# GpSimd's weight splits held back behind given heads' probabilities, in a two-layer transformer kernel

## The chip, the cores and the metric

The kernel runs on the eight cores of one Trainium2 chip. Every core runs the same program on two of the sixteen batch rows; no core talks to another. The time of an execution is the device time of its slowest core, in microseconds (us). A core has five engines with queues of their own: TensorE (PE, matmuls, with its weight loads as PEld), VectorE (DVE), ScalarE (ACT), GpSimd (POOL) and SyncE (SP, which here issues transfers). They meet only at semaphores: an instruction adds to one when it is done, another engine waits until it has reached a number.

## The reference

The input x has shape 16 x 512 x 128. Two layers follow each other, each of the form "x plus attention of the normalised x, plus a feed-forward network of the normalised x":

```python
xn = _layernorm(x)
x = x + _L0_attn_ref(xn, Q, K, V, W) + _L0_ffn_ref(xn, w_gate, w_up, w_down)
xn = _layernorm(x)
x = x + _L1_attn_ref(xn, Wq, Wv, Wo, bo) + _L1_ffn_ref(xn, router_w, w_gate, w_up, w_down)
```

The attention of layer 0 has 16 causal heads with queries, keys and values of 64 numbers, made by Q, K and V from xn and brought back to 128 by W (the output weights):

```python
q = jnp.einsum('qdh,bcd->bhcq', Q, x) * sq
k = jnp.einsum('qdh,bcd->bhcq', K, x) * sq
v = jnp.einsum('vdh,bcd->bhcv', V, x) * sv
att = jnp.einsum('bhcq,bhCq->bhcC', q, k) / d_query
p = jax.nn.softmax(jnp.where(causal, att, -jnp.inf), axis=-1)
y = jnp.einsum('bhcC,bhCv->bhcv', p, v)
z = jnp.einsum('dvh,bhcv->bcd', W, y) * (math.sqrt(d_embed / d_value) / num_heads)
```

Its feed-forward network has a hidden width of 384 and integer weights that are scaled by 1/127. Layer 1 has rotary attention with 16 heads and a mixture of eight experts.

## The kernel before

Each core keeps its two rows (1024 tokens of 128 numbers) in SBUF. Most matmuls are made from halves in 16-bit floats: a weight or an activation is written as a high half and a low half (the rest), and three products of halves are added. **A split** makes these two halves of a weight: `split` on GpSimd writes the high half with a `tensor_scalar` (L472) and the low half with a `tensor_tensor` that subtracts it from the loaded weight (L474). The list `rest` gives the order: values (`v`), second quarter of queries and keys (`qk1`), third quarter (`qk2`), output weights (`w`), fourth quarter (`qk3`), then the FFN's gate and up weights and its down weights (scaled from integers first, L468 and L469), then layer 1's first weights (`wqv`) and `router`. The first quarter (`qk0`) is split by ScalarE and VectorE. The list `pieces` holds the experts' weights, which GpSimd splits later; each piece waits for `prob_ready` to reach a number in `BEFORE_PIECE`. TensorE waits with `wait_split` by the place of a name in `rest`: for the values in unit 0, for `qk1`, `qk2`, `qk3` at the end of units 0, 2 and 4, for `w` in unit 2, for the FFN's weights from unit 4 on.

Attention of layer 0 runs over 16 units, eight per batch row; a unit is a pair of heads j = 0, 1, and head number g is 2 x unit + j. The engines go through a unit in orders written out by hand. For one head:

- TensorE projects queries and keys together (`project_qk`, L692; in unit 0 apart, L685), and scores them against each other (`scores`, L728 and the causal mask L730) into four blocks of rows, in three banks.
- VectorE takes the negative maximum of each block (`maxima`, four reductions L915 that read PSUM). ScalarE takes the exponentials with their sums into SBUF (L834).
- VectorE inverts the sums (L921) and multiplies the four blocks by them in place, in SBUF (`normalise`, four L925). The last one adds one to `prob_ready`, so `prob_ready` at n means that heads 0 to n - 1 are normalised.
- TensorE turns the blocks (`turn`, ten transposes L746), ScalarE copies them (L845), and TensorE weighs the values (`weigh_values`, L758) and projects the result out (`project_out`, L771). The values come from `project_values` (L706).

The halves of queries and keys come from ScalarE (L825) and VectorE (`qk_low`, L906, from PSUM and the high half) and are then moved between partitions by SyncE: four transfers per head (`move`, L977 and L978), issued one after another; between the heads of two units SyncE also issues the loads of later weights.

On TensorE a unit goes: scores of head 0; output of the unit two back; transposes of the previous unit's head 1; projection of the next unit's head 1; scores of head 1; values weighed for the previous unit; transposes of head 0; projection of head 0 two units on; projection of this unit's values. On VectorE it goes: maxima of head 0, `qk_low`, the addition of an earlier unit's output, `normalise` of head 0, maxima of head 1, `qk_low`, `y_low`, `normalise` of head 1. In between VectorE takes a few small steps of the normalisation statistics of batch row 1 (`STEPS0`: L520 to L547, on 128 x 4 values; the first of them stand ahead of `normalise` of head 0). The normalised row 1 itself is made by GpSimd (`norm0.normalise(pool, 1)`, L570), behind the seven first splits.

Of the kernel before, what the change touches and what calls it, by code (L numbers as in the profile page):

```python
# [27 lines left out]
ALL_BATCH, SEQ, D = 16, 512, 128  # L28
# [5 lines left out]
NPAIR = H // 2  # L34
# [136 lines left out]
def program(nc, c):  # L171

    w, norm0, at0, ffn, at1, experts, beside = (
        c.weights, c.norm0, c.attention0, c.ffn0, c.attention1, c.experts, c.beside)
# [3 lines left out]
    with nc.Block() as block:  # L178
        @block.sync
        def _(sp):  # L180

            w.load_first(sp)
            for u in range(UNITS):
                at0.move(sp, u)
                w.load_later(sp, u)
            experts.store(sp)
# [112 lines left out]
        @block.gpsimd  # L299
        def _(pool):  # L300
            w.constants(pool)
            pool.wait_ge(norm0.lo_done, 1)
            w.split(pool, 0, w.LAYER1)
            norm0.normalise(pool, 1)
            w.split(pool, w.LAYER1, len(w.rest))
            beside.gpsimd(pool)
            w.split_pieces(pool, 2, 8)
            c.norm1.newton(pool, 0)
            c.norm1.normalise(pool, 0)
            w.split_pieces(pool, 8, 12)  # L310
            pool.wait_ge(at0.prob_ready, 27)
            at1.clear(pool)
            at1.gpsimd_first(pool)
            for k in range(NHID):
                ffn.gpsimd_gate(pool, 0, k)
            for k in range(NHID):
                ffn.gpsimd_high(pool, 0, k)
                ffn.low(pool, 0, k)
            at1.gpsimd(pool)

            for u in expert_units[:-1]:
                for k in range(NFH):
                    experts.low(pool, u, k)


class Weights:
# [4 lines left out]
    def __init__(self, nc, c, ctx, layer0):  # L331
        def sb(name, shape, dt=F32):
            return layer0.enter_context(nc.sbuf_tensor(f"loaded_{name}", shape, dt))

        def sem(name):
            return ctx.enter_context(nc.semaphore(f"w_{name}"))

        self.c = c
        self.qk, self.v, self.w = sb("qk", [P, H * 2 * DQ]), sb("v", [P, H * DQ]), sb("w", [P, NPAIR * D])
        self.ffn_int, self.ffn = sb("ffn_int", [P, 2 * HID], I32), sb("ffn", [P, 2 * HID])  # L340
        self.down_int, self.down = sb("down_int", [P, HID], I32), sb("down", [P, HID])
        self.wqv, self.router = sb("wqv", [P, 2, D]), sb("router", [P, E])
        self.moe, self.moe_down = sb("moe", [P, E, 2, FH]), sb("moe_down", [P, E, NFH, D])
        self.x_loaded = [sem(f"x_loaded{b}") for b in range(BATCH)]
        self.loaded = {n: sem(f"{n}_loaded") for n in ("qk0", "qk1", "qk2", "qk3", "v", "w", "ffn", "layer1", "moe0", "moe1",
                                                       "moe2", "moe3", "moe_down0", "moe_down1",
                                                       "constants")}

        self.hi_done, self.first_split = sem("hi_done"), sem("first_split")
        self.pool_hi, self.pool_scaled, self.split_done = sem("pool_hi"), sem("pool_scaled"), sem("split_done")  # L350
        self.piece_hi, self.piece_split = sem("piece_hi"), sem("piece_split")
        self.ident_ready = sem("ident_ready")
        qk = [a[:, :, :].rearrange("p h d -> p (h d)") for a in c.QK]
        self.first = self.qk[:, 0:self.QUARTER], [a[:, 0:self.QUARTER] for a in qk]
        quarters = [slice(n * self.QUARTER, (n + 1) * self.QUARTER) for n in range(4)]
        self.rest = [
            ("v", "v", 16, self.v[:, :], [a[:, :] for a in c.VT]),
            ("qk1", "qk1", 16, self.qk[:, quarters[1]], [a[:, quarters[1]] for a in qk]),
            ("qk2", "qk2", 16, self.qk[:, quarters[2]], [a[:, quarters[2]] for a in qk]),
            ("w", "w", 16, self.w[:, :], [a[:, :, :].rearrange("p h d -> p (h d)") for a in c.W]),  # L360
            ("qk3", "qk3", 16, self.qk[:, quarters[3]], [a[:, quarters[3]] for a in qk]),
            ("ffn", "ffn", 32, self.ffn[:, :], [a[:, 0, :, :].rearrange("p n h -> p (n h)") for a in c.ffn]),
            ("ffn_down", "ffn", 32, self.down[:, :],
             [a[:, 0, :, :].rearrange("p t d -> p (t d)") for a in c.ffn_down]),
            ("wqv", "layer1", 32, self.wqv[:, :, :], [a[:, :, :] for a in c.wqv]),
            ("router", "layer1", 32, self.router[:, :], [a[:, :] for a in c.router])]
        pairs = [slice(e, e + 2) for e in range(0, E, 2)]
        self.pieces = ([(f"moe{e // 2}", self.moe[:, e, :, :], [a[:, e, :, :] for a in c.moe])
                        for e in range(E)] +
                       [(f"moe_down{n // 2}", self.moe_down[:, two, :, :], [a[:, two, :, :] for a in c.moe_down])  # L370
                        for n, two in enumerate(pairs)])


    LAYER1 = 7

    BEFORE_PIECE = (12, 14, 16, 17, 18, 19, 20, 21, 23, 24, 25, 26)

# [84 lines left out]
    def split(self, pool, first, end):  # L462
        for n in range(first, end):
            name, needs, amount, src, (hi, lo) = self.rest[n]
            pool.wait_ge(self.loaded[needs], amount)
            if name == "ffn":

                pool.tensor_scalar(self.ffn[:, :], self.ffn_int[:, :], INT_SCALE, 1.0, ALU.mult, ALU.mult)  # L468
                pool.tensor_scalar(self.down[:, :], self.down_int[:, :], INT_SCALE, 1.0, ALU.mult, ALU.mult  # L469
                                   ).then_inc(self.pool_scaled, 1)  # L470
                pool.wait_ge(self.pool_scaled, 1)
            pool.tensor_scalar(hi, src, 1.0, 1.0, ALU.mult, ALU.mult).then_inc(self.pool_hi, 1)  # L472
            pool.wait_ge(self.pool_hi, n + 1)
            pool.tensor_tensor(lo, src, hi, ALU.subtract).then_inc(self.split_done, 1)  # L474
# [1460 lines left out]
```

## Time and profile before

| what | us |
|---|---|
| median of three runs (lowest to highest) | 406.43 (406.19 to 406.92) |
| the profiled execution, its own time | 407.63 |
| span of its slowest core, core 0 | 405.5 |
| spans of the eight cores | 402.7 to 405.5 |
| busy on core 0: TensorE, VectorE, ScalarE, GpSimd | 368.6, 306.9, 278.9, 144.3 |

The span of a core runs from its first to its last instruction; the execution's time is 2.1 us longer than the longest span. Positions in the trace are counted from the start of the core's span. The granted clock is the share of full speed that TensorE was given, 1.00 for 2.4 GHz and 0.50 for 1.2 GHz; a value between them is a mean over a stretch that had both. TensorE's ends are modelled, so starts are the surer numbers. The output weights, the values and a quarter of queries and keys are 128 partitions with 1024, 1024 and 512 values each.

### The profile page before, as it was taken

Reading aid. Unit: us, or ns where it says so; the run is one execution under the profiler, and the core shown is the slowest. Engines: PE = TensorE matmul, PEld = TensorE weight load, DVE = VectorE, ACT = ScalarE, POOL = GpSimd, SP = SyncE. Lnnn points to the kernel's source line nnn. Section 1 sums busy time; section 2 is a strip of 40 time slices with the busy share of each in tenths; the row PEclk is TensorE's granted clock in tenths of the full one; section 3 lists DMA queues with packets and bytes.
Section 4 is the critical chain, followed back from the end, with each engine's and each line's share of the span. In section 5 each row is a group of like instructions: output and inputs, shape, how many; then the busy total and the mean of one; then the engine's idle time right before and its main releaser. Section 6 shows DMA issues by size and latency. Waiting matters only on the chain.

```text
span 405.5 us, 8443 instructions; the slowest of 8 cores (402.7 to 405.5 us)
## 1 busy us (share of the span) xinstructions
PE 368.6 (91%) x2978; PEld 215.2 (53%) x2978; DVE 306.9 (76%) x735; ACT 278.9 (69%) x637; POOL 144.3 (36%) x183
## 2 busy tenths in 40 slices
PE   4859999999999999986997699899999989999995
PEld 4526667666677667754654334223333325566663
DVE  2587988888887988796769988998787713666665
ACT  1237889999887889865755665667767684556552
POOL 1591040144432373492054167210000003555651
PEclk9786999999999999997999999999999999999999
DMA  4713555554544243232000000000000000000000
GB/s 89 230 40 75 132 130 128 128 127 95 130 102 109 58 115 85 63 73 45 2 1 2 0 2 0 2 0 2 0 2 0 2 0 2 2 0 26 4 2 26
DMA packets 15209, 20.57 MB, mean 51 GB/s; under 512 B 2752, under 2 KB 9152, under 8 KB 15168
## 3 DMA queue, kind: packets, MB, share of 16 engines
q1 hardware_dynamic: 15024, 19.78, 20.4%
q10 hardware_dynamic: 144, 0.26, 0.5%
q8 instruction: 24, 0.39, 0.4%
q14 instruction: 17, 0.14, 0.1%
HBM read 7.71 MB, written 0.52 MB: 20 GB/s over the span
## 4 chain that ended last, share of the span: by engine, by line
PE 68%; DVE 22%; ACT 5%; issue 2%; DMA 1%; DVEq 0%; ACTq 0%
PE psum L1010 11%; PE psum L746 7%; PE psum L728 7%; DVE at_neg_max L1751 7%; PE psum L758 6%; PE psum L1563 6%; PE psum L1537 5%; PE psum L1021 5%; DVE at_prob L925 5%; PE psum L1550 4%; PE psum L692 4%; PE psum L706 3%; ACT at_prob L834 2%; DVE at_neg_max L915 2%; PE psum L771 2%
## 5 line engine op out<-in xcount | busy, mean ns | idle before, releaser
L1751 DVE TENSOR_REDUCE at_neg_max<-psum 128x1 f32<-128x512 f32 x128 | 83.4, 684 | 15.7 <-PE psum L1537 15.6
L834 ACT ACTIVATE at_prob<-psum,at_neg_max 128x512 f32<-128x512 f32 (+3 forms) x128 | 65.8, 527 | 30.6 <-DVE at_neg_max L915 30.6
L1702 ACT ACTIVATE at_probT<-psum 128x1024 f32<-128x1024 f32 x64 | 62.6, 1022 | 28.4 <-PE psum L1550 28.0
L915 DVE TENSOR_REDUCE at_neg_max<-psum 128x1 f32<-128x512 f32 (+3 forms) x128 | 53.9, 481 | 8.7 <-PE psum L730 8.5
L1537 PE MATMUL psum<-keys,qT 128*128 128x512 f16 x128 | 46.8, 384 | 8.4 <-DVE at_neg_max L1751 7.3
L1077 POOL TENSOR_TENSOR hidden_lo<-product,hidden_hi 128x512 f16<-128x512 f32 x33 | 37.6, 1158 | 39.5 <-ACT hidden_hi L1066 39.2
L925 DVE TENSOR_SCALAR at_prob<-at_prob,at_inv_total 128x128 f32<-128x128 f32 (+3 forms) x128 | 49.9, 452 | 1.1
L746 PE MATMUL psum<-ident,at_prob 128*128 128x128 f32 x320 | 42.5, 281 | 7.6 <-DVE at_prob L925 7.4
L728 PE MATMUL psum<-at_key,at_query 128*128 128x128 f16 (+7 forms) x256 | 47.9, 307 | 0.2 <-DVE at_key L901 0.2
L845 ACT ACTIVATE at_probT<-psum 128x512 f32<-128x512 f32 (+3 forms) x128 | 45.9, 464 | 0.2
L746 PEld LDWEIGHTS psum<-ident,at_prob 128*128 128x128 f32 x320 | 35.3, 143 | 10.9 <-DVE at_prob L925 8.2
L1550 PE MATMUL psum<-at_qmT,keys 128*128 128x512 f16 x128 | 37.8, 380 | 2.1 <-ACT at_qmT L1669 1.1
L758 PE MATMUL psum<-at_probT,at_val 128*64 128x512 f32 (+3 forms) x256 | 38.0, 439 | 0.2
L1537 PEld LDWEIGHTS psum<-keys,qT 128*128 128x128 f16 x128 | 11.5, 96 | 48.6 <-DVE at_neg_max L1751 43.9
L1084 DVE TENSOR_TENSOR product<-act_gate,psum 128x512 f32<-128x512 f32 x35 | 24.0, 687 | 13.4 <-PE psum L1010 8.5
L1563 PE MATMUL psum<-at_probT,val 128*32 128x512 f32 x256 | 33.5, 603 | 0.0
L1047 ACT ACTIVATE act_gate<-psum 128x512 f32<-128x512 f32 x32 | 19.1, 597 | 18.8 <-PE psum L1010 18.7
L758 PEld LDWEIGHTS psum<-at_probT,at_val 128*64 128x64 f32 x256 | 17.0, 136 | 21.0 <-issue 16.9
L730 PE MATMUL psum<-causal,identb 128*128 128x128 bf16 x128 | 27.1, 223 | 0.0
L728 PEld LDWEIGHTS psum<-at_key,at_query 128*128 128x128 f16 (+1 forms) x256 | 20.7, 100 | 11.5 <-issue 1.8
L834 ACT ACTIVATION_READ_ACCUMULATOR at_prob<-psum,at_neg_max 128x1 f32 x128 | 26.0, 203 | 0.0
L1106 DVE SCALAR_TENSOR_TENSOR x<-psum,dense_w,x 128x128 f32<-128x128 f32 x64 | 18.0, 343 | 8.5 <-PE psum L1021 8.4
(240 smaller groups left out, 797.7 us busy)
## 6 DMA issues: line engine op xcount, KB each, us to landing
at_key<-at_halves SPq DMA_DIRECT2D x60, 128.0 KB, 2.4
at_query<-at_halves SPq DMA_DIRECT2D x60, 64.0 KB, 2.0
loaded_moe<-in_moe SPq DMA_DIRECT2D x4, 512.0 KB, 4.5
loaded_moe_down<-in_moe_down SPq DMA_DIRECT2D x2, 512.0 KB, 5.2
keys<-in_keys SPq DMA_DIRECT2D x4, 256.0 KB, 3.3
loaded_qk<-in_qk SPq DMA_DIRECT2D x3, 256.0 KB, 7.7
x<-in_L_attn_x SPq DMA_DIRECT2D x2, 256.0 KB, 6.3
loaded_v<-in_v SPq DMA_DIRECT2D x1, 512.0 KB, 4.5
```

Of the source, the lines that this page charges most:

```text
L728: pe.matmul(self.place[i], query[:, i * P:(i + 1) * P], key[:, 0:(i + 1) * P], start=n == 0, stop=False)
L746: mm = pe.transpose(bank[:, at + (i - kb) * P:at + (i - kb + 1) * P], self.prob[j][i][:, kb * P:(kb + 1) * P], self.c.ident[:, :])
L758: mm = pe.matmul(self.mix_bank[j * DQ:(j + 1) * DQ, kb * P:SEQ], self.val[:, kb, j * DQ:(j + 1) * DQ], self.probT[j][kb][:, :], start=kb = ...
L834: op = act.activation(self.prob[j][i][:, :], self.place[i], ACT.Exp, bias=self.neg_max[j][:, i:i + 1], accum_out=self.total[j][:, i:i + 1])
L845: op = act.activation(self.probT[j][kb][:, :], bank[:, at:at + SEQ - kb * P], ACT.Copy)
L915: op = dve.tensor_reduce(self.neg_max[j][:, i:i + 1], self.place[i], AX_X, ALU.max, negate=True)
L925: op = dve.tensor_scalar(prob, prob, self.inv_total[j][:, i:i + 1], None, ALU.mult)
L1537: pe.matmul(self.max_bank[n % 2], self.qT[:, g, t * P:(t + 1) * P], self.c.keys[:, s, 0, :], start=True, stop=True).then_inc(self.max_scor ...
L1550: mm = pe.matmul(self.s_bank[half][:, n * SEQ:(n + 1) * SEQ], self.c.keys[:, s, 1, key * P:(key + 1) * P], self.qmT[group % 2][:, :], star ...
L1563: mm = pe.matmul(self.y_bank[s * STRIP:(s + 1) * STRIP, :], self.val[:, key, g * GH + s, :], self.probT[group % 2][:, s, key, :], start=ke ...
L1702: act.activation(self.probT[group % 2][:, s, 2 * half:2 * half + 2, :].rearrange("p k t -> p (k t)"), self.s_bank[half], ACT.Exp, scale=RO ...
L1751: dve.tensor_reduce(self.neg_max[group % 2][:, t, s:s + 1], self.max_bank[n % 2], AX_X, ALU.max, negate=True).then_inc(self.max_done, 1)
```

## The change

GpSimd's order of splits changes, and five of them get a wait.

- The output weights are split in two halves, `w0` and `w`. They now come ahead of the third quarter, not behind it; the name `w`, which TensorE waits for, is the second half.
- `BEFORE_SPLIT` names what `prob_ready` must have reached ahead of a split: 1 for `w0`, 2 for `w`, 3 for `qk2`, 4 for `qk3`. The FFN's weights wait for 6 ahead of their scaling and for 7 ahead of the first split.
- The normalisation of batch row 1 on GpSimd moves ahead of the FFN's splits, and waits for `prob_ready` at 5.
- The values, `qk1`, the down weights, `wqv` and `router` get no wait of their own.

```diff
@@ gpsimd block @@
             pool.wait_ge(norm0.lo_done, 1)
-            w.split(pool, 0, w.LAYER1)
+            w.split(pool, 0, w.FFN)
+            pool.wait_ge(at0.prob_ready, 5)
             norm0.normalise(pool, 1)
-            w.split(pool, w.LAYER1, len(w.rest))
+            w.split(pool, w.FFN, len(w.rest))
@@ Weights.__init__ @@
+        w = [a[:, :, :].rearrange("p h d -> p (h d)") for a in c.W]
+        halves = [slice(n * NPAIR * D // 2, (n + 1) * NPAIR * D // 2) for n in range(2)]
         self.rest = [
             ("v", "v", 16, self.v[:, :], [a[:, :] for a in c.VT]),
             ("qk1", "qk1", 16, self.qk[:, quarters[1]], [a[:, quarters[1]] for a in qk]),
+            ("w0", "w", 16, self.w[:, halves[0]], [a[:, halves[0]] for a in w]),
+            ("w", "w", 16, self.w[:, halves[1]], [a[:, halves[1]] for a in w]),
             ("qk2", "qk2", 16, self.qk[:, quarters[2]], [a[:, quarters[2]] for a in qk]),
-            ("w", "w", 16, self.w[:, :], [a[:, :, :].rearrange("p h d -> p (h d)") for a in c.W]),
             ("qk3", "qk3", 16, self.qk[:, quarters[3]], [a[:, quarters[3]] for a in qk]),
@@ Weights @@
-    LAYER1 = 7
+    FFN = 6
+
+    BEFORE_SPLIT = {"w0": 1, "w": 2, "qk2": 3, "qk3": 4, "ffn": 6}
@@ split @@
             pool.wait_ge(self.loaded[needs], amount)
+            if name in self.BEFORE_SPLIT:
+                pool.wait_ge(self.c.attention0.prob_ready, self.BEFORE_SPLIT[name])
             if name == "ffn":
...
                 pool.wait_ge(self.pool_scaled, 1)
+                pool.wait_ge(self.c.attention0.prob_ready, self.BEFORE_SPLIT[name] + 1)
```

## Rows read from the trace of the kernel before

**Rows 1.** Windows of core 0: busy (count) by engine, then granted clock, DMA share, GB/s.

```profile
26.00:31.00 5.00, 0.31 (x2) 0.31 (x3) 4.96 (x8) 0.00 (x0) 4.83 (x6) 0.54 0.19 41
...
41.00:140.00 99.00, 98.65 (x891) 68.28 (x890) 84.15 (x221) 86.87 (x266) 30.11 (x36) 1.00 0.50 116
```

**Rows 2.** The chain that ended last: start us, us, engine, tile, line, count.

```profile
30.69 2.40 PE psum L746 x10
...
68.83 1.10 PE psum L746 x10
```

**Rows 3.** Timeline of VectorE: start us, us, engine, line, operation, tiles, shapes, count.

```profile
24.36 0.29 DVE L525 TENSOR_TENSOR norm_means<-norm_stats 128x4 f32<-128x4 f32 x1
...
26.66 3.97 DVE L925 TENSOR_SCALAR at_prob<-at_prob,at_inv_total 128x128 f32<-128x128 f32 x4
30.56 1.67 DVE L915 TENSOR_REDUCE at_neg_max<-psum 128x1 f32<-128x512 f32 x4
...
33.45 0.18 DVE L921 RECIPROCAL at_inv_total<-at_total 128x4 f32<-128x4 f32 x1
...
36.69 1.69 DVE L915 TENSOR_REDUCE at_neg_max<-psum 128x1 f32<-128x512 f32 x4 [1.75 <-PE psum L730]
...
46.62 1.68 DVE L915 TENSOR_REDUCE at_neg_max<-psum 128x1 f32<-128x512 f32 x4
...
50.08 1.48 DVE L925 TENSOR_SCALAR at_prob<-at_prob,at_inv_total 128x128 f32<-128x128 f32 x4
```

**Rows 4.** Timeline of GpSimd, same columns.

```profile
24.60 0.61 POOL L472 TENSOR_SCALAR QK_hi<-loaded_qk 128x512 f16<-128x512 f32 x1
25.30 1.15 POOL L474 TENSOR_TENSOR QK_lo<-loaded_qk,QK_hi 128x512 f16<-128x512 f32 x1
...
27.80 0.83 POOL L472 TENSOR_SCALAR ffn_hi<-loaded_ffn 128x768 f16<-128x768 f32 x1
...
31.08 0.91 POOL L474 TENSOR_TENSOR ffn_down_lo<-loaded_down,ffn_down_hi 128x384 f16<-128x384 f32 x1
...
53.59 0.40 POOL L472 TENSOR_SCALAR wqv_hi<-loaded_wqv 128x256 f16<-128x256 f32 x1
54.07 0.67 POOL L474 TENSOR_TENSOR wqv_lo<-loaded_wqv,wqv_hi 128x256 f16<-128x256 f32 x1
```

**Rows 5.** Timeline of all engines, first stretch: VectorE's small steps of batch 0.

```profile
7.69 0.17 DVE L525 TENSOR_TENSOR norm_means<-norm_stats 128x4 f32<-128x4 f32 x1
...
8.19 0.17 DVE L531 TENSOR_SCALAR norm_t<-norm_t 128x4 f32<-128x4 f32 x1
```

**Rows 6.** Timeline of VectorE, heads 6 to 8.

```profile
61.41 1.67 DVE L915 TENSOR_REDUCE at_neg_max<-psum 128x1 f32<-128x512 f32 x4
...
66.00 1.28 DVE L925 TENSOR_SCALAR at_prob<-at_prob,at_inv_total 128x128 f32<-128x128 f32 x4
67.38 1.68 DVE L915 TENSOR_REDUCE at_neg_max<-psum 128x1 f32<-128x512 f32 x4
68.98 0.68 DVE L906 SCALAR_TENSOR_TENSOR at_halves<-psum,at_halves 128x512 f16<-128x512 f32 x1
```

**Rows 7.** Timeline of TensorE's matmuls.

```profile
25.41 0.23 PE L730 MATMUL psum<-causal,identb 128*128 128x128 bf16 x1
...
32.97 0.59 PE L692 MATMUL psum<-xT_hi,QK_hi 128*128 128x512 f16 x1
...
44.55 0.38 PE L692 MATMUL psum<-xT_hi,QK_hi 128*128 128x512 f16 x1
```

**Rows 8.** Window of core 0, columns as in rows 1.

```profile
170.00:180.00 10.00, 8.07 (x75) 5.65 (x72) 8.68 (x17) 6.99 (x24) 9.79 (x11) 1.00 0.21 45
```

**Rows 9.** The same window of core 2.

```profile
170.00:180.00 10.00, 8.07 (x66) 5.27 (x65) 8.99 (x16) 6.99 (x22) 9.71 (x10) 0.90 0.28 59
```

**Rows 10.** Timeline of the queue of SyncE: issues of transfers.

```profile
34.63 0.60 SPq L978 DMA_DIRECT2D at_key<-at_halves  x1
```

**Rows 11.** The page's list of transfers: KB each, median us to landing.

```profile
at_key<-at_halves SPq DMA_DIRECT2D x60, 128.0 KB, 2.4
```

## Prediction

> **What bounds the kernel now.** I read the views in this order: the table of windows on core 0 (the slowest), the chain that ended last, then the timelines of VectorE, GpSimd and TensorE around the first attention unit. The reader is to see two regimes. From 41 to 140 us TensorE is busy 98.65 of 99 us at full clock, so nothing done for another engine there can gain. From 26 to 31 us it is busy 0.31 of 5 us, while VectorE and GpSimd are both busy nearly all the time, and the granted clock is 0.54, mostly the lower level, 1.2 GHz [rows 1]. The chain passes from VectorE's normalisation of head 0 straight to TensorE's first transposes at 30.69 [rows 2]. So this stage is bounded by that normalisation.
>
> The VectorE timeline says why it is late. L525 to L531 are six instructions on 128x4 values, L921 is a seventh; from the first of them at 24.36 to the start of L925 at 26.66 they take 2.30 us, and the four multiplies L925 then take 3.97 [rows 3]. Through all of that GpSimd runs splits back to back, the last of the query and key quarters and those of the FFN's weights [rows 4]. With GpSimd idle the six steps take 0.50 from the first start to the last [rows 5], and four L925 take 1.28 [rows 6]. The four reductions L915 at 30.56 ran under a split as well and took 1.67, as they do at 61.41 with GpSimd idle [rows 3, 6]: an instruction that reads PSUM is not held up, one that reads and writes SBUF is.
>
> **The change, part by part.** *Waits ahead of the splits.* GpSimd still splits the values and the second quarter at once; the output weights come third now, and wait for head 0's probabilities. GpSimd is then idle while VectorE goes through the small steps and L925 of head 0. Queued behind the wait are only the other splits, the normalisation of batch 1 and the later GpSimd work; no engine asks for any of it before head 0 is done.
>
> The steps up to L925 become 0.50 and about 0.3 for the last two starts, 0.8 in place of 2.30: 1.5 us less. L925 becomes 1.28 in place of 3.97: 2.69 less. Head 0's probabilities come 4.2 us earlier, at 26.4, and the transposes start at about 26.5. L921 also needs ScalarE's exponentials of head 0. TensorE's last scores of head 1 overwrite what these read, and they end at 25.64 [rows 7]; so the exponentials are done by about 25, when L921 wants them. At worst that costs 0.4.
>
> *What comes next.* The reductions of head 1, its exponentials, and L906, which lets TensorE project unit 2 (L692), all move up with it, by 4.2: L692 from 32.97 to 28.8. Before, everything from L692 to the first reduction of unit 1 (L915 at 36.69) ran at 1.2 GHz: 3.72 us [rows 3, 7]. At 2.4 GHz the same three L692, twelve L706 and first L728, up to their reduction, take 2.07 one unit later (44.55 to 46.62) [rows 3, 7]: 1.65 less, if the clock holds. VectorE does not stop it: L921 of head 1 comes 2.89 after the first reduction of that head (30.56 to 33.45) [rows 3], so at 29.3, and L925 ends at 30.8, with 28.8 + 2.07 = 30.85. So unit 1's first reduction moves from 36.69 to 30.85, by **5.85 us**. From there on the work is the same and TensorE soon the bound, so the shift is kept to the end.
>
> *The splits that now run later.* They are released at the end of an L925, and what follows on VectorE reads PSUM: four reductions and L906, 2.3 us (67.38 to 69.66) [rows 6]. A split of a quarter takes 1.85 (24.60 to 26.45) [rows 4]. So the halves of the output weights, the third and the fourth quarter fit, each behind one head. Two halves cost GpSimd two starts more than one whole, on an idle engine: nothing. The cover is that window; outside it each would cost what L925 lost above. They are needed late: the output weights in unit 2, the third quarter at its end, the fourth two units on. The normalisation of batch 1 began with L925 of head 4 and stretched it to 1.48 [rows 3]; it now begins behind it: 0.2 less where TensorE is the bound, counted as nothing.
>
> The FFN weights are the part that does not fit. Behind head 6 (its L925 ends at about 61.5 in the old time) the four instructions from 27.80 to 31.99 take 4.19 [rows 4], to 65.7. The splits of the next layer's first weights and of the router follow with no wait of their own: 0.40, 0.67 and two small ones [rows 4]. L925 of head 7 runs 66.00 to 67.28 [rows 6], right in them. Bounds: 0.2, by head 4 which met the normalisation, and 2.69, by head 0, where each L925 waited out about one GpSimd instruction. It is nearest to the second, with shorter partners, so I take 1.1. VectorE is then late by 1.0 at the reductions at 67.38, and the L906 of 68.98 ends at 70.7; TensorE wants to project behind its transposes, which end at 69.93 [rows 2, 6]. So TensorE loses about **0.8 us**, between 0 and 2.4.
>
> The Trainium skill ("SBUF — State Buffer", Who interferes with whom) has the port pair that GpSimd and VectorE share as an exclusive lock, whose loser waits for the other's whole instruction. By that rule no mere 0.2 is possible at head 7, and the loss would be the full 0.8 to 2.4; head 0 bears the rule out (2.69 lost), head 4 (0.2 lost) does not show it.
>
> *The clock.* TensorE's matmuls before the stall end at 25.64 [rows 7], in the new kernel too; then it is idle to 26.5, transposes for 1.1 [rows 2], is idle again to 28.8, and works on. The nearest stretch is that of 170 to 180, where VectorE was held up by GpSimd in the same manner: on core 0 the clock stayed at 1.00 [rows 8], on core 2 it fell, to a mean of 0.90 [rows 9]. In the old stall it fell to the lower level [rows 1]. So both are possible, core by core, and the slowest of eight counts. Ends: 0 if it holds everywhere; 1.65 if the stretch from L692 runs at 1.2 GHz as before; up to 1 more if it stays low behind that. I take the middle of the first two, **0.85**.
>
> **Sum**: 5.85 - 0.8 - 0.85 = 4.2 us. The profiled execution took 407.63 with a span of 405.5 on core 0; the span becomes 401.3, that execution 403.4. The median of the runs was 1.2 below it, 406.43, so the forecast is **402.2 us**.
>
> **Rivals.**
> *The clock holds on all cores* and the collision costs 0 to 0.8: 5.0 to 5.85 less, about 400.9. For it: core 0 from 170 to 180. Against: eight cores must hold.
> *The clock falls and stays low* on the slowest core: 5.85 - 0.8 - 1.65, and 0 to 1 more: 2.4 to 3.4 less, about 403.5. For it: the old stall.
> *The key's transfer takes over.* Head 1 of unit 1 cannot score before its halves are moved. The last of their four issues stood 1.7 behind the L692 start at 32.97, which the same L906 released (34.63) [rows 10], and such a transfer lands 2.4 later [rows 11]. In the new time that is 28.8 + 1.7 + 2.4 = 32.9, and TensorE wants it about 3 behind unit 1's first reduction, at 33.8: 0.9 to spare. Each microsecond beyond costs one; were the transfer three times as long, 3.9 would be lost and 406.1 be left, no change. Nothing in the profile makes it so long.
> *Slower.* The work that left the idle stage now runs where TensorE is the bound. If the normalisation of batch 1, the FFN scaling and the FFN splits each meet an L925 at head 0's price, 2.69, that is 8.1 against 5.85: 408.7. It decides from three full collisions on. Against it: their windows, of which by the sum only one is missed.
>
> **How the numbers follow.** Forecast (3.4 to 5.0 less, 401.4 to 403.0) 0.48; clock holds 0.22; clock stays low 0.18; transfer or no gain 0.06; slower 0.06. Range: from 399.9 (5.85 and some tenths by which the late stretches of the slowest core can fall better) to 404.4 (2.0 less: clock low and a dearer collision); it leaves out the last two. About 0.2%, 0.8 us, is what a measurement of this kernel cannot tell from no change. Faster by more than that 0.88, within it 0.05, slower 0.07.
>
> **What would show it.** Right: four L925 of head 0 in about 1.3 us with GpSimd idle beside them; transposes at about 26.5; unit 1's first L915 4 to 6 us earlier; the windows from 41 on shifted but unchanged; L925 of head 7 longer than 1.28, beside the split of the next layer's weights. Wrong: L925 of head 0 still near 4 us, an idle TensorE ahead of unit 1's L728 behind a transfer, several L925 of heads 1 to 9 over 2 us, or a gain at head 0 that is gone by 140.

## The result, and the profile after

The changed kernel took 402.31 us (median of six runs, 401.49 to 402.91), the kernel before, timed together with it, 406.68 (six runs, 406.19 to 407.45): ratio 0.9892, with 95% from 0.9876 to 0.9908. The forecast was 402.2. The profiled execution took 402.25; its slowest core is core 5, with a span of 400.1, and the eight spans lie between 398.1 and 400.1. In three executions of the kernels below and of the kernel before, the cores of one die ran at a lower granted clock and took over 450 us; no median or ratio here counts them.

In the new listing the lines stand 9 lower: L906, L915, L921 and L925 are now L915, L924, L930 and L934; TensorE's L692, L706, L728 and L746 are L701, L715, L737 and L755.

First the windows of core 5, with the columns of [rows 1]:

```profile
26.00:31.00 5.00, 3.20 (x29) 2.33 (x29) 4.75 (x16) 3.39 (x13) 1.77 (x2) 1.00 0.36 79
...
35.00:140.00 105.00, 104.58 (x950) 72.60 (x949) 90.22 (x241) 92.09 (x283) 39.93 (x54) 1.00 0.52 116
...
170.00:180.00 10.00, 6.77 (x55) 4.15 (x53) 9.88 (x15) 3.94 (x13) 9.02 (x6) 1.00 0.19 41
180.00:190.00 10.00, 7.26 (x62) 6.01 (x61) 6.17 (x16) 7.54 (x22) 0.00 (x0) 0.66 0.18 39
```

From 26 to 31 TensorE is busy 3.20 of 5 us where it was busy 0.31 on core 0 [rows 1] and 1.45 on core 5, and on this core the clock is at the higher level; on the seven others it fell, as told further down. From 35 on TensorE is full (104.58 of 105): the full stretch that began at 41 now begins at 35. GpSimd's work in it has grown, and TensorE does not show it. From 170 to 180 VectorE is full (9.88 of 10) and TensorE waits, and from 180 on the clock falls; one of the experiments takes that up.

The timeline of VectorE on core 5 (the columns of [rows 3]):

```profile
24.93 0.17 DVE L534 TENSOR_TENSOR norm_means<-norm_stats 128x4 f32<-128x4 f32 x1
...
25.50 0.17 DVE L930 RECIPROCAL at_inv_total<-at_total 128x4 f32<-128x4 f32 x1
25.70 1.27 DVE L934 TENSOR_SCALAR at_prob<-at_prob,at_inv_total 128x128 f32<-128x128 f32 x4
26.89 1.68 DVE L924 TENSOR_REDUCE at_neg_max<-psum 128x1 f32<-128x512 f32 x4
...
31.32 1.69 DVE L924 TENSOR_REDUCE at_neg_max<-psum 128x1 f32<-128x512 f32 x4
...
44.71 1.28 DVE L934 TENSOR_SCALAR at_prob<-at_prob,at_inv_total 128x128 f32<-128x128 f32 x4
...
60.42 1.70 DVE L934 TENSOR_SCALAR at_prob<-at_prob,at_inv_total 128x128 f32<-128x128 f32 x4
```

From the first small step to the start of L934 it is 0.77 us (2.30 before), and the four L934 take 1.27 (3.97 before) [rows 3]. The first reduction of unit 1 stands at 31.32, where it stood at 36.69.

The timeline of GpSimd on the same core; the bracket at a row's end is the idle time before it and what ended it:

```profile
18.06 1.15 POOL L483 TENSOR_TENSOR QK_lo<-loaded_qk,QK_hi 128x512 f16<-128x512 f32 x1
27.14 0.62 POOL L481 TENSOR_SCALAR W_hi<-loaded_w 128x512 f16<-128x512 f32 x1 [7.92 <-DVE at_prob L934]
27.84 1.15 POOL L483 TENSOR_TENSOR W_lo<-loaded_w,W_hi 128x512 f16<-128x512 f32 x1
31.43 0.62 POOL L481 TENSOR_SCALAR W_hi<-loaded_w 128x512 f16<-128x512 f32 x1 [2.44 <-DVE at_prob L934]
...
46.09 3.13 POOL L579 TENSOR_SCALAR norm_normed<-x,norm_means,norm_rstd 128x128 f32<-128x128 f32 x4 [2.86 <-DVE at_prob L934]
...
60.08 0.40 POOL L481 TENSOR_SCALAR wqv_hi<-loaded_wqv 128x256 f16<-128x256 f32 x1
60.56 0.67 POOL L483 TENSOR_TENSOR wqv_lo<-loaded_wqv,wqv_hi 128x256 f16<-128x256 f32 x1
```

GpSimd stands still for 7.92 us, right through VectorE's small steps and L934 of head 0. Each held split starts about 0.2 behind an L934, while VectorE reads PSUM; the reductions at 26.89, under the first one, keep their 1.68. Only the split of the next layer's weights meets an L934, that of head 7: 1.70 where the same head took 1.28 before [rows 6].

And TensorE's rows that answer to [rows 7], on the same core:

```profile
25.97 0.23 PE L739 MATMUL psum<-causal,identb 128*128 128x128 bf16 x1
27.03 1.31 PE L755 MATMUL psum<-ident,at_prob 128*128 128x128 f32 x10 [0.83 <-DVE at_prob L934]
29.31 0.38 PE L701 MATMUL psum<-xT_hi,QK_hi 128*128 128x512 f16 x1 [0.97 <-DVE at_halves L915]
```

The idle time of about 5 us is now two of 0.83 and 0.97, and L701 takes 0.38, not 0.59.

**Core by core.** Cores do not start the stage at the same time, because their x lands at different times. So I count from the first `qk_low` (L906 before, L915 after) to unit 1's first reduction, as read from each core's VectorE timeline, and call it the opening:

| core | 0 | 1 | 2 | 3 | 4 | 5 | 6 | 7 | mean |
|---|---|---|---|---|---|---|---|---|---|
| opening before | 13.83 | 12.57 | 13.82 | 13.77 | 13.72 | 12.29 | 12.26 | 12.27 | 13.07 |
| opening after | 8.21 | 9.45 | 8.81 | 8.53 | 8.50 | 7.90 | 8.20 | 8.79 | 8.55 |

The rest, from that reduction to the end of the span, is 368.1 to 368.9 before and 368.3 to 368.8 after: the gain is made in the opening and kept. By the means it is 13.07 - 8.55 = 4.52, which agrees with the medians (406.68 - 402.31 = 4.37). Openings and rests are those of one profiled execution of each kernel.

### The profile page after: what moved, and what is told of

The parts are those of the page before. It is cut to its first block, busy times and chain, and to the rows that moved or that the text cites. A ratio compares the mean times of both kernels' runs of the same rounds, so it can differ in the third digit from the quotient of the medians.

```text
span 400.1 us, 8452 instructions; the slowest of 8 cores (398.1 to 400.1 us)
## 1 busy us (share of the span) xinstructions
PE 367.7 (92%) x2978; PEld 214.3 (54%) x2978; DVE 302.9 (76%) x735; ACT 278.5 (70%) x637; POOL 144.3 (36%) x185
## 4 chain that ended last, share of the span: by engine, by line
PE 68%; DVE 22%; ACT 5%; issue 3%; DMA 1%; DVEq 0%; ACTq 0%
PE psum L1019 11%; PE psum L755 7%; DVE at_neg_max L1760 7%; PE psum L737 7%; PE psum L767 6%; PE psum L1572 6%; PE psum L1546 5%; PE psum L1030 5%; DVE at_prob L934 4%; PE psum L1559 4%; PE psum L701 4%; DVE at_neg_max L924 3%; PE psum L715 3%; ACT at_prob L843 3%; PE psum L780 2%
## 5 line engine op out<-in xcount | busy, mean ns | idle before, releaser
L924 DVE TENSOR_REDUCE at_neg_max<-psum 128x1 f32<-128x512 f32 (+3 forms) x128 | 53.9, 482 | 6.9 <-PE psum L739 6.7
L934 DVE TENSOR_SCALAR at_prob<-at_prob,at_inv_total 128x128 f32<-128x128 f32 (+3 forms) x128 | 47.4, 433 | 1.1
L737 PE MATMUL psum<-at_key,at_query 128*128 128x128 f16 (+7 forms) x256 | 47.3, 305 | 0.2 <-DVE at_key L910 0.2
L755 PE MATMUL psum<-ident,at_prob 128*128 128x128 f32 x320 | 41.5, 276 | 3.3 <-DVE at_prob L934 3.2
L755 PEld LDWEIGHTS psum<-ident,at_prob 128*128 128x128 f32 x320 | 34.4, 141 | 6.7 <-DVE at_prob L934 4.0
L737 PEld LDWEIGHTS psum<-at_key,at_query 128*128 128x128 f16 (+1 forms) x256 | 20.5, 99 | 11.3 <-issue 1.5
```

The lines of the kernel that those rows point to most:

```text
L737: pe.matmul(self.place[i], query[:, i * P:(i + 1) * P], key[:, 0:(i + 1) * P], start=n == 0, stop=False)
L755: mm = pe.transpose(bank[:, at + (i - kb) * P:at + (i - kb + 1) * P], self.prob[j][i][:, kb * P:(kb + 1) * P], self.c.ident[:, :])
L924: op = dve.tensor_reduce(self.neg_max[j][:, i:i + 1], self.place[i], AX_X, ALU.max, negate=True)
L934: op = dve.tensor_scalar(prob, prob, self.inv_total[j][:, i:i + 1], None, ALU.mult)
```

## The experiments

Ten kernels ran. The ratio is always to the kernel before, timed together with it, with its 95% interval; the change itself has 0.9892. Each diff is against the changed kernel. Where lines are shifted again the text says which instruction is meant.

### The order without the waits

```diff
-            pool.wait_ge(at0.prob_ready, 5)
...
-    BEFORE_SPLIT = {"w0": 1, "w": 2, "qk2": 3, "qk3": 4, "ffn": 6}
+    BEFORE_SPLIT = {}
...
-                pool.wait_ge(self.c.attention0.prob_ready, self.BEFORE_SPLIT[name] + 1)
```

> The new order, the halves of the output weights and the earlier normalisation of batch 1, but no wait on the probabilities ahead of any split. Theory (GpSimd's splits hold up VectorE's small steps and L925 of head 0, and only the waits change that): GpSimd runs through as before, head 0's four L925 take 3.3 to 4.0 us again, the first reduction of unit 1 comes 12 to 14 us after the first L906, and the time is that of before, 406.0 to 407.5. Rival (the order or the smaller pieces help by themselves): 402 to 404.

Measured: 407.57 us, ratio 1.0003 (0.999 to 1.0016). VectorE on core 0:

```profile
23.75 1.12 DVE L532 TENSOR_TENSOR norm_means<-norm_stats 128x4 f32<-128x4 f32 x1
24.80 0.15 DVE L533 TENSOR_TENSOR norm_t<-norm_stats 128x4 f32<-128x4 f32 x1
24.88 0.57 DVE L534 TENSOR_TENSOR norm_t<-norm_stats 128x4 f32<-128x4 f32 x1
...
25.56 1.13 DVE L537 TENSOR_TENSOR norm_t<-norm_t 128x4 f32<-128x4 f32 x1
...
26.89 1.27 DVE L932 TENSOR_SCALAR at_prob<-at_prob,at_inv_total 128x128 f32<-128x128 f32 x4
...
46.66 1.48 DVE L932 TENSOR_SCALAR at_prob<-at_prob,at_inv_total 128x128 f32<-128x128 f32 x4
...
52.32 3.61 DVE L932 TENSOR_SCALAR at_prob<-at_prob,at_inv_total 128x128 f32<-128x128 f32 x4
```

GpSimd on core 0:

```profile
23.70 1.15 POOL L481 TENSOR_TENSOR QK_lo<-loaded_qk,QK_hi 128x512 f16<-128x512 f32 x1
24.83 0.62 POOL L479 TENSOR_SCALAR QK_hi<-loaded_qk 128x512 f16<-128x512 f32 x1
25.53 1.15 POOL L481 TENSOR_TENSOR QK_lo<-loaded_qk,QK_hi 128x512 f16<-128x512 f32 x1
46.65 3.55 POOL L577 TENSOR_SCALAR norm_normed<-x,norm_means,norm_rstd 128x128 f32<-128x128 f32 x4 [19.97 <-DVE norm_rstd L554]
...
52.49 1.64 POOL L481 TENSOR_TENSOR ffn_lo<-loaded_ffn,ffn_hi 128x768 f16<-128x768 f32 x1
```

The time is that of before, as expected; the way to it is not. With the FFN splits behind the normalisation, the queue of early splits is shorter and ends as L932 of head 0 starts, so that one takes 1.27. But three of the small steps each last as long as the GpSimd instruction beside them (1.12 beside 1.15, 0.57 beside 0.62, 1.13 beside 1.15), and L932 starts 4.64 behind the first `qk_low`, where the change has 2.28. The opening is 10.91 on the mean, 2.2 better than before. Then the FFN splits meet L932 of head 5, 3.61, and the rest of the span is 371.0 on most cores, about 2.4 longer. The two cancel: the order by itself is worth nothing in time, though it moves the loss.

### The halves of the output weights let go at once

```diff
-    BEFORE_SPLIT = {"w0": 1, "w": 2, "qk2": 3, "qk3": 4, "ffn": 6}
+    BEFORE_SPLIT = {"qk2": 1, "qk3": 2, "ffn": 6}
```

> No wait ahead of the halves of the output weights; the third quarter waits for 1, the fourth for 2, the rest as in the change. The halves then run right behind the second quarter, until about 23.5, while VectorE is at reductions from PSUM and at L906. Theory: only GpSimd's work between about 24 and 26.5 costs anything, so head 0 is as fast as with the change (L925 1.28 us) and the time is the change's within 0.8 us, 401.5 to 403. Rival (any GpSimd work in this stage costs): 0.5 to 2 us more, 403 to 404.5.

Measured: 402.38 us, ratio 0.9874 (0.9855 to 0.9893), the same as the change, as the theory had it. The halves run from 18.6 to 22.3 on core 0, ahead of the small steps, and head 0 loses nothing: L934 starts 2.28 behind the first `qk_low` on every core and takes 1.27. VectorE on core 0:

```profile
23.60 1.27 DVE L934 TENSOR_SCALAR at_prob<-at_prob,at_inv_total 128x128 f32<-128x128 f32 x4
```

What matters is not how many splits stand early, but that none runs beside the small steps and L934.

### One wait in front of the burst

```diff
-            pool.wait_ge(at0.prob_ready, 5)
...
-    BEFORE_SPLIT = {"w0": 1, "w": 2, "qk2": 3, "qk3": 4, "ffn": 6}
+    BEFORE_SPLIT = {"w0": 1}
...
-                pool.wait_ge(self.c.attention0.prob_ready, self.BEFORE_SPLIT[name] + 1)
```

> Only the first half of the output weights waits, for head 0; all other waits are gone, so behind head 0 GpSimd runs the halves and two quarters back to back for 7.5 us, into L925 of head 1 (3.1 us behind head 0's). Theory: head 0 keeps its 1.28 us, head 1's four L925 are held up to 2.5 to 3.5 us, and as the reductions of unit 1 stand behind them on VectorE that is lost in time: 403.5 to 404.5, half of the gain. Rival (only head 0 matters, later collisions are hidden): 402.3 within 0.8 us.

Measured: 407.32 us, ratio 1.0016 (0.9998 to 1.0033). I had expected that half of the gain would stay; all of it went. VectorE on core 7:

```profile
28.14 0.50 DVE L540 SCALAR_TENSOR_TENSOR norm_var<-norm_t 128x4 f32<-128x4 f32 x1
...
28.89 1.02 DVE L546 TENSOR_SCALAR norm_rstd<-norm_t 128x4 int32<-128x4 int32 x1
...
30.02 2.76 DVE L932 TENSOR_SCALAR at_prob<-at_prob,at_inv_total 128x128 f32<-128x128 f32 x4
...
51.67 3.61 DVE L932 TENSOR_SCALAR at_prob<-at_prob,at_inv_total 128x128 f32<-128x128 f32 x4
```

Head 0 is free, but the burst it releases (26.20 to 33.80) runs over head 1: 0.50 for 0.15, 1.02 for 0.17 and 2.76 for 1.27. The opening is 10.23 on all cores, 2.3 more than the 7.90 of the change's core 5 and 1.7 more than the change's mean. The FFN splits then meet head 5 again, which my expectation had left out, and the rest is 370.4 on five cores, where the change has 368.3 to 368.8. On cores 3 and 7 it is 372.5, and there the collision also cost the clock, as the window of core 7 shows (on core 0 it held at 1.00):

```profile
50.00:62.00 12.00, 9.93 (x77) 6.47 (x76) 10.34 (x22) 7.24 (x23) 6.34 (x10) 0.86 0.61 111
```

### The two groups of waits apart

The FFN's waits alone, with that of the normalisation:

```diff
-    BEFORE_SPLIT = {"w0": 1, "w": 2, "qk2": 3, "qk3": 4, "ffn": 6}
+    BEFORE_SPLIT = {"ffn": 6}
```

> The change without the waits for heads 0 to 3: halves of the output weights, third and fourth quarter run through right behind the second quarter; the normalisation of batch 1 and the FFN keep theirs (5, 6 and 7). If the two parts of the change add up: head 0 as with the order alone, unit 1's first reduction 9.4 to 11.4 us behind the first L906, but the rest from there to the end as with the change, 368.1 to 368.8: 404.5 to 405.5. Rival (the waits of heads 0 to 3 make all of the gain): 407.

The four waits of the output weights and the quarters alone:

```diff
-            pool.wait_ge(at0.prob_ready, 5)
...
-    BEFORE_SPLIT = {"w0": 1, "w": 2, "qk2": 3, "qk3": 4, "ffn": 6}
+    BEFORE_SPLIT = {"w0": 1, "w": 2, "qk2": 3, "qk3": 4}
...
-                pool.wait_ge(self.c.attention0.prob_ready, self.BEFORE_SPLIT[name] + 1)
```

> The change without the waits of the normalisation of batch 1 (5) and of the FFN's splits (6 and 7); those of heads 0 to 3 stay. If the two parts add up: head 0 and unit 1 as with the change (7.9 to 9.5 us), but the FFN's splits follow the normalisation at once and meet L925 of head 5, which takes 3 us or more, and from unit 1's first reduction to the end it is 370.4 to 371.1: 404.5 to 405. Rival (only head 0 counts): 402.3 within 0.8 us.

Measured: 405.37 us, ratio 0.9958 (0.9942 to 0.9975), for the first, and 405.05, ratio 0.9956 (0.9938 to 0.9974), for the second. The first has an opening of 9.4 to 11.2 and the rest of the change (367.8 to 368.5); the second an opening of 7.9 to 8.75 and a rest of 369.9 to 371.1, with L932 of head 5 on core 0:

```profile
50.15 3.61 DVE L932 TENSOR_SCALAR at_prob<-at_prob,at_inv_total 128x128 f32<-128x128 f32 x4
```

Both times are those expected if the two parts add up. So the gain has two parts in two places. From no waits (1.0003) either group alone gives about 0.0046, 1.9 us, and both together 0.0111, 4.5 us, somewhat more than the sum but within the intervals.

### GpSimd work that nobody waits for

```diff
+    DUMMIES = 14
...
+            if name == "w0":
...
+                for k in range(self.DUMMIES):
+                    wait(pool, self.dummies, k - 1)
+                    pool.tensor_scalar(scratch[k % 2], self.v[:, 0:512], 1.0, 1.0, ALU.mult, ALU.mult
+                                       ).then_inc(self.dummies, 1)
...
```

> The change, and 14 multiplications of 512 columns by 1 on GpSimd ahead of the first wait, from SBUF to buffers that are not in use yet; nothing waits for them but GpSimd's next split. They keep GpSimd busy from 19.6 to about 28.3. Theory (the port that both engines need): head 0's four L925 take 2.3 to 3 us, the small steps 1 us more, the first reduction of unit 1 moves back by 2 to 4 us and the time is 404 to 406.5, though no data waits for the added work. Rival (not GpSimd's presence but the splits' own data or the semaphores): L925 1.28 us and 402.3 within 0.8 us.

Measured: 405.32 us, ratio 0.9952 (0.9937 to 0.9967). VectorE on core 0, where GpSimd's multiplies start at 23.12, 23.71, 24.29, 24.87 and so on, 0.62 each:

```profile
23.09 0.66 DVE L545 TENSOR_TENSOR norm_t<-norm_stats 128x4 f32<-128x4 f32 x1
23.68 0.66 DVE L546 TENSOR_TENSOR norm_t<-norm_stats 128x4 f32<-128x4 f32 x1
24.37 0.56 DVE L548 TENSOR_SCALAR norm_means<-norm_means 128x4 f32<-128x4 f32 x1
24.84 0.66 DVE L549 TENSOR_TENSOR norm_t<-norm_t 128x4 f32<-128x4 f32 x1
25.43 0.68 DVE L550 TENSOR_SCALAR norm_t<-norm_t 128x4 f32<-128x4 f32 x1
26.00 0.17 DVE L940 RECIPROCAL at_inv_total<-at_total 128x4 f32<-128x4 f32 x1
26.21 1.51 DVE L944 TENSOR_SCALAR at_prob<-at_prob,at_inv_total 128x128 f32<-128x128 f32 x4
```

The results of this load are read by nobody, and it took 2.4 us back by the ratios (0.006 of 407), 3.1 by the mean opening (11.67). Each of these five steps of 0.16 or 0.17 waits out one GpSimd instruction (the one before them, L544, met only the end of one and took 0.21); the reciprocal, in the same train, keeps its 0.17. The rest of the span is 368.1 to 368.8, as in the change. This shows the cause of the first term by itself: GpSimd running beside VectorE, not the order in which weights come. The multiplies count up a semaphore, as the splits do; that this is not the cause is seen in the reciprocal and in the reductions from PSUM, which do so too and keep their length. Of the 3.1, by the means of the cores, 2.6 lie in the small steps, where I had expected 1, and only 0.2 in L944 (1.27 to 1.90, where I had expected 2.3 to 3), because the load ended in it or just ahead of it. So for L934 itself this load shows little; its part is shown by the heads 1 and 5 above (2.76 and 3.61).

The Trainium skill ("SBUF — State Buffer", Who interferes with whom) says that a VectorE instruction with two SBUF inputs contends with a GpSimd instruction that reads SBUF, and one with a single SBUF input does not, outside the modes that use the shared pair. The 0.66 of the two-input steps and the 0.17 of the reciprocal agree. Its rule that the loser waits for the winner's whole instruction agrees with 0.66 beside 0.62, and with 1.12 beside 1.15. It does not show where both start within 0.01 us: head 4 in the kernel without waits took 1.48 for 1.27, and the normalisation beside it 3.55 for 3.13, a small loss on either side. L548, L550 and L944 take one tensor from SBUF and were held up too (0.56, 0.68 and 1.51); whether they run in the modes that use the shared pair, as they would have to by the first of these rules, no run here shows.

### TensorE kept busy in the two idle stretches

```diff
+            if u == 0:
+                self.keep_warm(pe, 7, 14)
             for k in range(len(self.TURNS)):
                 self.turn(pe, unit, 0, k)
+            if u == 0:
+                pe.wait_ge(self.lo_done, 1)
+                self.keep_warm(pe, 1, 16)
...
+    def keep_warm(self, pe, bank, count):
+        for _ in range(count):
+            pe.matmul(self.c.banks(bank)[:, 0:P], self.c.identb[:, :], self.c.identb[:, :], start=True, stop=True)
```

> The change, and in unit 0 TensorE fills its two idle stretches behind head 1's scores (about 0.85 and 1.0 us) with 14 and 16 matmuls of 128x128 into banks whose content is overwritten next; they add no result. Theory (the clock that falls on most cores between 24.7 and 26.7 costs them 0.3 to 1.5 us up to unit 1's first reduction): the granted clock stays at 1.00 on all or nearly all cores between 24 and 31, that reduction comes 7.9 to 8.1 us behind the first L906 on all of them, and the time falls by 0 to 0.6 us, since the slowest core of the profiled run held its clock already: 401.7 to 402.4. Rival (the added matmuls come late themselves, or the clock falls anyway): 402.3 to 403.2.

Measured: 401.62 us (401.04 to 402.76), ratio 0.9875 (0.9853 to 0.9896), just below the range of the theory. The window 26 to 31 of core 3, first in the changed kernel:

```profile
26.00:31.00 5.00, 4.79 (x29) 3.35 (x30) 4.20 (x14) 4.22 (x14) 2.17 (x3) 0.66 0.38 83
```

and with the extra matmuls:

```profile
26.00:31.00 5.00, 4.88 (x56) 3.82 (x54) 4.71 (x15) 4.17 (x14) 2.12 (x3) 1.00 0.39 84
```

The clock held on all eight cores, and the opening is 7.89 or 7.90 on each, that of the changed kernel's core 5, the only one on which it had held. The mean of the openings was 8.55: in that execution the clock costs the change 0.65 us on the mean and up to 1.55 (core 1). By times alone the two kernels can't be told apart, since the intervals overlap; the openings and the clock do it.

### A wait for the next layer's weights

```diff
-    BEFORE_SPLIT = {"w0": 1, "w": 2, "qk2": 3, "qk3": 4, "ffn": 6}
+    BEFORE_SPLIT = {"w0": 1, "w": 2, "qk2": 3, "qk3": 4, "ffn": 6, "wqv": 8}
```

> The change, and the split of layer 1's first weights waits for 8, so it no longer meets L925 of head 7. That L925 goes from 1.70 back to 1.28 us. By the prediction's term the time falls by about 0.8 us, to 401.5. By the rival (VectorE is late by 0.4 us there, and TensorE has more slack than that): no change within 0.4 us, and the time from unit 1's first reduction to the end stays at 368.1 to 368.8 us.

Measured: 402.41 us, ratio 0.9889 (0.987 to 0.9907). On core 5 that split now starts at 61.74, behind head 7, which is back at its length (first the row of VectorE, then that of GpSimd):

```profile
60.30 1.27 DVE L934 TENSOR_SCALAR at_prob<-at_prob,at_inv_total 128x128 f32<-128x128 f32 x4
61.74 0.40 POOL L481 TENSOR_SCALAR wqv_hi<-loaded_wqv 128x256 f16<-128x256 f32 x1 [1.74 <-DVE at_prob L934]
```

The rest of the span is 368.1 to 368.6, beside 368.3 to 368.8. The collision cost VectorE 0.4 us and the end about 0.2 by the means of these rests, which the times can't tell from nothing: the rival is right, the prediction's 0.8 is not.

### The same cure for the next layer's rotation

With the opening cured, the chain of the changed kernel has this left in it (start, us, engine, tile and line):

```profile
167.77 2.16 DVE at_prob L934 x3
170.04 1.50 DVE at_prob L934
174.61 4.85 DVE at_prob L934 x4
```

Heads 27 and 28 take 3.8 and 4.85, beside GpSimd's rotation of layer 1, which follows its clearing without a pause. This kernel clears at the start of the program and spreads the rotation behind heads 26 to 30 (`prob_ready` at 27 to 31):

```diff
             w.constants(pool)
+            at1.clear(pool)
...
             pool.wait_ge(at0.prob_ready, 27)
-            at1.clear(pool)
...
+        behind(28)
...
+        behind(29)
...
+            behind(30 if g == 0 else 31)
...
+        heads = self.c.attention0.prob_ready
+        self.rotate(pool, 0, H, self.rotating, 0, self.rotated_ready, lambda n: pool.wait_ge(heads, n))
+        self.copy_strips(pool, 0, lambda n: pool.wait_ge(heads, n))
```

It has the wait of the experiment above too.

> The change with wqv's wait for 8, and the same treatment of the next place where GpSimd meets L925: heads 27 and 28, which take 3.75 and 4.84 us in the change beside layer 1's clearing and rotation. The clearing goes to the start of the program, and the rotation and the copies of the strips are cut so that each piece waits for head 26, 27, 28, 29 or 30. Theory (each microsecond that GpSimd takes from VectorE's L925 in a stage that TensorE or VectorE bounds is a microsecond of the end): both take about 1.3 us, 6.0 us less on VectorE, TensorE's idle time and the fallen clock around 182 go with it, and unit 1's first reduction to the end falls from 368.4 to 361 to 365: 395.5 to 399.5. Rival (the rotation comes too late for layer 1, whose first maxima wait for it): less than 2 us, above 400.4.

Measured: 395.17 us (394.48 to 395.99), ratio 0.9711 (0.9689 to 0.9733). The rest of the span is 360.7 to 360.9, 7.7 less than after the change. Both are a little below what was expected. A window of 22 us over these heads on core 5, first in the changed kernel:

```profile
165.00:187.00 22.00, 16.03 (x135) 11.13 (x132) 17.50 (x31) 13.70 (x42) 13.88 (x13) 0.88 0.25 54
```

and with the rotation spread:

```profile
160.00:182.00 22.00, 20.99 (x196) 14.64 (x196) 18.21 (x49) 19.48 (x60) 10.22 (x9) 1.00 0.33 72
```

TensorE is busy 20.99 instead of 16.03 of 22 us, and the clock no longer falls. The two lengthened heads explain 2.5 + 3.6 = 6.1 of the 7.7; the clock is the likely rest, not measured apart. The earlier clearing and the spreading were not tried apart either.

### Both

The extra matmuls and the spread rotation in one kernel.

> The same with the added matmuls that keep TensorE's clock in unit 0. If the two are independent: 0.3 to 1 us below the one without them, 395 to 399; unit 1's first reduction 7.9 us behind the first L906 on all cores. Rival (what the clock gives in unit 0 is taken back later): the same time within 0.3 us.

Measured: 394.45 us (394.30 to 394.71), ratio 0.9687 (0.9671 to 0.9703): the best version, a little below the expected 395. The opening is 7.90 on all cores, the rest 360.7 to 361.0. On core 0 one L943 (the same instruction as L934), that of head 28, and GpSimd's rows, each with its start behind an L943:

```profile
172.18 1.27 DVE L943 TENSOR_SCALAR at_prob<-at_prob,at_inv_total 128x128 f32<-128x128 f32 x4
...
169.04 1.27 POOL L1874 TENSOR_TENSOR packed<-rotated,crossed 128x512 f16<-128x512 f32 x1 [1.66 <-DVE at_prob L943]
...
173.60 1.16 POOL L1878 TENSOR_TENSOR packed<-rotated,packed 128x512 f16<-128x512 f32 x1 [2.05 <-DVE at_prob L943]
179.05 2.75 POOL L1888 TENSOR_TENSOR packed_max<-packed,zero 128x1536 f16<-128x1536 f16 x1 [4.29 <-DVE at_prob L943]
```

## Why the prediction came out right

**The opening: right.** The forecast moved unit 1's first reduction from 13.83 behind the first `qk_low` to 7.99 (30.85 less the 22.86 at which core 0 began), if the clock held. On core 5, where it held, it is 7.90, and so it is on all cores with the extra matmuls. The causes are the ones named: 1.5 in the small steps, 2.7 in the four multiplies, and the rest in L692 to L728, which no longer run at the lower level. The load that nobody waits for shows the contention alone. One premise was too wide: not every instruction that reads and writes SBUF is held up. The reciprocal (0.17) was not, and neither were the batch statistics L520, which took 0.86 for four beside a split of 2.12 and 0.87 with GpSimd idle.

**The later splits: right, but only together with their spacing.** All held splits ran clear of the multiplies, while VectorE reads PSUM or waits, and the rest of the span did not grow; of those queued behind them without a wait, one met head 7. With one wait only the splits meet heads 1 and 5, without the FFN's waits head 5, and each meeting costs about 2 us. The "slower" rival had about the right price per collision (2.3 at head 5 for the 2.69 assumed) and the wrong count: heads 4 and 5 met nothing. What the prediction didn't see is that the FFN's and the normalisation's waits are worth as much as the four others: the new order without them runs the FFN splits into head 5.

**The collision at head 7: the term that was mis-sized.** It was 0.8, from an assumed lengthening of 1.1. L934 grew by 0.42, and the end lost about 0.2. The splits there are short (0.40 and 0.67) and the first was all but over as L934 began; I had scaled from head 0, beside whose multiplies GpSimd ran instructions of 0.51 to 1.64. The way from there to the end fits: put into the prediction's own sum, 0.42 makes TensorE lose 0.05, not 0.8. The 0.8 to 2.4 that it worked out for waits by whole instructions did not come either.

**The clock: right in size.** The forecast took 0.85, between 0 and 1.65. It fell on seven cores of eight (a mean of 0.66 to 0.79 from 26 to 31, where it was 0.50 to 0.67 on all eight before) and cost 0.3 to 1.55, on the mean 0.65. That is one execution: with wqv's wait and with the spread rotation, which do the same in the opening, it held on three and on four cores, and the mean openings were 8.38 and 8.18, 0.5 and 0.3 above 7.90.

**The sum: 4.2 forecast, 4.37 by the medians**, that close in part by luck: two errors stand against each other. The collision took 0.6 to 0.8 too much off. And the profile of before was read on core 0, whose opening was 13.83 where the mean was 13.07: 0.76 of the gain there is not to be had on most cores. From the mean, 13.07 - 7.90 - 0.65 = 4.52. The profiled spans fell by more, 405.5 - 400.1 = 5.4: core 0 before against core 5 after is 13.83 - 7.90 = 5.93, less the 0.56 by which core 5 got its x later (23.42 against 22.86).

**The transfer of the key: did not show.** No idle TensorE stands ahead of unit 1's scores, and the full stretch begins at 35.

**Open.** Why the clock held on core 5 of the changed kernel and fell on the seven others, with the same instructions and idle times, these runs do not say. How VectorE's and GpSimd's instructions take turns when neither is clearly first was seen at heads 4 and 7 alone, and not tried apart.

## What to carry to other kernels

Look for VectorE instructions that read and write SBUF and are far longer than their like elsewhere, with GpSimd busy beside them: if the chain runs through them, time GpSimd's work by a semaphore into the windows in which VectorE reads PSUM. Hold it back piece by piece, one piece per window; one wait in front of the whole queue only moves the collision to the next head. When it works, look along the chain for the same signature again: here the second place was worth 7 us, more than the change itself.

## What the runs showed of the hardware

- A VectorE instruction need not be large to be held up. A step on 128x4 values that takes 0.16 us alone took 0.56 to 0.68 beside a GpSimd multiply of 0.62, and 1.12 beside a subtraction of 1.15. The reciprocal on 128x4 (0.17), the batch statistics (0.86 for four) and instructions that read PSUM (1.67 for four reductions) were not held up.
- A stall of another engine costs twice: in the kernel before, in the changed one and in that with one wait, a collision also left TensorE idle and its clock fell to the lower level (means of 0.54 from 26 to 31, 0.66 from 180 to 190 and 0.86 from 50 to 62), and the work behind it ran slower (L692 took 0.59 for 0.38). In the opening, thirty small matmuls held it on all eight cores, in both kernels that had them.
